# Attention over two layers on Trainium2: scores that stay in PSUM, turned value products, and loads moved on the SyncE queue

## The chip, the cores and the metric

One Trainium2 chip, eight cores, each with two of the sixteen batch entries; the cores exchange nothing. The metric is device time in microseconds (us) of the slowest core. Engines are named as the profile names them: PE (TensorE), DVE (VectorE), ACT (ScalarE), POOL (GpSimd), SP (SyncE, which here only issues DMAs).

## The reference

Two layers, each a gated cross attention and a gated feed-forward part, on x of 100 x 128 per batch entry, with a context of 1444 x 128. Cut to what matters:

```python
x = x + tanh(g_xattn[0]) * L0_xattn(ctx, layernorm(x))   # 8 heads of 64; keys = LN(ctx) and 100 latents
x = x + tanh(g_ffn[0]) * tanh(layernorm(x) @ W @ A1 @ A2 + b)
x = x + tanh(g_xattn[1]) * L1_xattn(layernorm(x), ctx)   # 16 heads of 64; keys = ctx
x = x + tanh(g_ffn[1]) * L1_ffn(layernorm(x))            # 8 experts, top 2, 128 -> 512 -> 128

# each attention
sim = einsum('bhid,bhjd->bhij', q, k) * scale
attn = softmax(sim, axis=-1)
out = einsum('bhij,bhjd->bhid', attn, v) @ Wout
```

## The kernel before

The rows of an attention are pairs (head, query), 800 in layer 0 and 1600 in layer 1. They are cut into tiles of up to 128 rows. There are four jobs: jobs 0 and 1 are layer 0 of the two batch entries (7 tiles each, 1544 keys in 13 blocks of 128), jobs 2 and 3 are layer 1 (13 tiles each, 1444 keys in 12 blocks). So tiles run from 0 to 39, and a job begins at tile 0, 7, 14 and 27. The last tile of a layer 0 job has 32 rows, of a layer 1 job 64. Wq and Wk are multiplied together ahead ("folds", 12 of them, PE L566, into Amat), and so are Wv and Wout (Mmat), so the keys and the values of a job are both the context rows themselves. Every f32 operand of a large product is split into two f16 parts (hi and lo), and a product is three passes: hi*hi, lo*hi, hi*lo. XThi and XTlo hold the context with its columns on partitions (for scores), Xhi and Xlo the same context by rows (for values).

The main loop has one step for each tile g, and every engine has its own part of it:

- PE: `scores(g, c)` for four banks of 361 keys (L644 to L646), the pieces in FIRST, the transpose `Z` of the result of tile g-4 (L589), `values(g - 3)` (L664 to L666, 36 or 39 matmuls of 128 columns), then the pieces in MIDDLE and END.
- DVE: `copy_max` (L1064) copies the scores of a tile from PSUM into `prob` in SBUF, two halves of 722 columns, and takes their maximum with it; L1101 makes `negm`, the negative maximum of the row; then `prob_lo(g - 1)` (L1073: Plo = prob - Phi), `rinv_of(g - 1)` (L1080, L1083: 1 / sum), then the events of the step.
- ACT: Exp of `prob` in place (L841) with the row sum, the lower 768 columns of Phi (L830, `prob_hi`), the pieces' copies, and Zs (L855), the values' result by 1 / sum.
- POOL: the upper columns of Phi (L546), small events, and then POOL_WORK[g]: work on the context (`ctx_norm` L448, `affine` L455 and L456, `ctx_lo` L472), `x_split` (L481, L482: raw context into Xhi and Xlo for layer 1), `w_split` (L491 to L493: one expert weight of 128 x 512 into hi and lo).
- SP: SP_WORK[g], then `turn_prob(g)` (L395): two DMA transposes that turn Phi and Plo into PThi and PTlo, of which there are two buffers, so that it waits until the values of tile g-2 are done. SP_WORK holds `again` (L366: the raw context once more), `turn_rows` (L376: Xhi to XThi for layer 1) and `weights` (L384: an expert weight).

The order on each engine is written out by hand in tables (FIRST, EARLY, MIDDLE, END, POOL_WORK, SP_WORK). A queue is served in order, so an instruction that waits holds all that stand behind it. Pieces share one PSUM bank, `side`, and are chained: PE begins a piece only when the copy of the one before is done. Pieces are named Q (queries of four heads through Amat, copied by ACT L784 and subtracted by DVE L996), X (context columns of job 1), fold, O (the output product of a job), T, F, H, R (the rest of the layer). After tile 39 stands TAIL: 16 units of the experts (`gu`, `down`) with the last pieces between them. Ahead of tile 0 stands a prologue that normalises the context (DVE L1195) and turns it on PE.

## Time and profile before

| what | us |
|---|---|
| median of 3 runs | 329.29 |
| lowest and highest run | 328.45, 331.89 |
| the profiled execution's own time | 329.11 |
| its span (first to last instruction, slowest core, 7) | 327.2 |
| PE, DVE, ACT, POOL busy in that span | 268.5, 239.2, 174.9, 169.0 |

The profile is one execution, taken on core 7; the other cores span 324.1 to 327.1 us. A busy figure is a sum over the whole span, in which stages follow each other with different limits, so the stages have to be read apart. The granted clock is a share of TensorE's full 2.4 GHz. The DMA share is the mean busy share of 16 DMA engines.

### The profile page before, as it was taken

How to read it: one execution, taken by the hardware profiler on the slowest of the kernel's cores; microseconds unless marked ns; L12 is line 12 of the kernel's file. 1: busy time of each engine (PE TensorE's matmuls, PEld its weight loads, DVE VectorE, ACT ScalarE, POOL GpSimd, SP SyncE). 2: the span in 40 equal slices, each digit the busy share in tenths (PEclk: the TensorE clock that was granted, in tenths of full speed). 3: DMA queues.
4: the chain of work that ended last, by engine and by line, in shares of the span. 5: the costliest groups of instructions: out<-in, count | busy, mean ns of one | idle time of the engine just before them, and what ended most of it. 6: DMA issues, size and time to landing. Idle time of an engine off the chain costs nothing.

```text
span 327.2 us, 7773 instructions; the slowest of 8 cores (324.1 to 327.2 us)
## 1 busy us (share of the span) xinstructions
PE 268.5 (82%) x2998; PEld 222.6 (68%) x2998; DVE 239.2 (73%) x557; ACT 174.9 (53%) x375; POOL 169.0 (52%) x199
## 2 busy tenths in 40 slices
PE   6786398749999466699979999999796988799994
PEld 5654276646778355387757787877685766789993
DVE  3689966875468545389997787786696997428995
ACT  1448426546464253276645657665365557445684
POOL 5496952480435022346774657577547568003434
PEclk9559569987799959599999999999997999999999
DMA  7973549850184999829999999999997998800000
GB/s 168 297 278 60 113 126 162 156 104 9 20 123 87 141 170 283 205 64 196 173 189 216 188 207 204 168 184 183 199 151 180 164 196 150 120 2 3 3 4 13
DMA packets 133118, 46.31 MB, mean 142 GB/s; under 512 B 128030, under 2 KB 128602, under 8 KB 132954
## 3 DMA queue, kind: packets, MB, share of 16 engines
q1 hardware_dynamic: 132650, 45.03, 72.3%
q10 hardware_dynamic: 432, 0.79, 0.9%
q8 instruction: 24, 0.39, 0.5%
q14 instruction: 12, 0.10, 0.1%
HBM read 13.82 MB, written 0.10 MB: 43 GB/s over the span
## 4 chain that ended last, share of the span: by engine, by line
PE 28%; DVE 14%; issue 8%; DMA 8%; ACT 4%; SPq 3%; POOL 1%; POOLq 0%; DVEq 0%
DMA PThi<-Phi 5%; DVE prob L1064 5%; PE vbank L664 4%; PE vbank L665 4%; PE vbank L666 4%; DMA PTlo<-Plo 3%; DVE Plo L1073 3%; PE score L644 3%; PE side L609 3%; PE score L645 2%; PE score L646 2%; SPq L376 2%; DVE first_raw L1146 2%; PE side L566 1%; PE side L589 1%
## 5 line engine op out<-in xcount | busy, mean ns | idle before, releaser
L1064 DVE TENSOR_SCALAR_CACHE_REDUCE prob<-score 128x722 f32<-128x722 f32 (+4 forms) x94 | 73.2, 808 | 25.6 <-PE score L646 24.6
L664 PE MATMUL vbank<-Xhi,PThi 128*128 128x128 f16 (+2 forms) x494 | 89.5, 225 | 2.6 <-DMA PTlo<-Plo 2.5
L546 POOL CAST Phi<-prob 128x768 f16<-128x768 f32 (+3 forms) x40 | 37.7, 943 | 100.4 <-ACT prob L841 84.1
L665 PE MATMUL vbank<-Xlo,PThi 128*128 128x128 f16 (+2 forms) x494 | 89.2, 225 | 0.0
L666 PE MATMUL vbank<-Xhi,PTlo 128*128 128x128 f16 (+2 forms) x494 | 89.0, 225 | 0.0
L1073 DVE TENSOR_TENSOR Plo<-prob,Phi 128x1536 f16<-128x1536 f32 (+3 forms) x40 | 78.5, 1963 | 7.4 <-DMA PTlo<-Plo 6.5
L841 ACT ACTIVATE prob<-prob,negm 128x1444 f32<-128x1444 f32 (+4 forms) x54 | 65.0, 1204 | 35.2 <-DVE negm L1101 35.1
L644 PE MATMUL score<-XThi,QThi 128*128 128x361 f16 (+4 forms) x174 | 57.5, 330 | 5.9 <-DVE QTlo L996 5.9
L645 PE MATMUL score<-XTlo,QThi 128*128 128x361 f16 (+4 forms) x174 | 57.0, 327 | 0.0
L646 PE MATMUL score<-XThi,QTlo 128*128 128x361 f16 (+4 forms) x174 | 56.3, 329 | 0.0
L664 PEld LDWEIGHTS vbank<-Xhi,PThi 128*128 128x128 f16 (+2 forms) x494 | 50.4, 102 | 4.2 <-issue 3.2
L665 PEld LDWEIGHTS vbank<-Xlo,PThi 128*128 128x128 f16 (+2 forms) x494 | 50.3, 102 | 0.3
L666 PEld LDWEIGHTS vbank<-Xhi,PTlo 128*128 128x128 f16 (+2 forms) x494 | 50.3, 102 | 0.0
L830 ACT ACTIVATE Phi<-prob 128x768 f16<-128x768 f32 (+2 forms) x40 | 33.7, 843 | 16.9 <-issue 13.5
L782 ACT ACTIVATE ZT<-side 128x128 f32<-128x128 f32 (+2 forms) x40 | 10.8, 271 | 37.9 <-PE side L589 37.9
L493 POOL TENSOR_TENSOR space<-wraw,space 128x512 f16<-128x512 f32 x24 | 29.2, 1215 | 2.0
L644 PEld LDWEIGHTS score<-XThi,QThi 128*128 128x128 f16 (+2 forms) x174 | 18.4, 106 | 16.8 <-DVE QTlo L996 6.1
L589 PE MATMUL side<-ident,Zs 128*128 128x128 f32 (+2 forms) x40 | 12.4, 310 | 18.0 <-ACT Zs L855 11.3
L646 PEld LDWEIGHTS score<-XThi,QTlo 128*128 128x128 f16 (+2 forms) x174 | 17.9, 103 | 10.7 <-issue 1.4
L645 PEld LDWEIGHTS score<-XTlo,QThi 128*128 128x128 f16 (+2 forms) x174 | 18.3, 105 | 9.2 <-issue 1.4
L589 PEld LDWEIGHTS side<-ident,Zs 128*128 128x128 f32 (+2 forms) x40 | 5.8, 145 | 25.0 <-issue 15.0
L523 POOL TENSOR_TENSOR coef<-coef,minus_half 100x1 f32<-100x1 f32 x16 | 8.8, 553 | 25.9 <-ACT coef L884 25.9
(176 smaller groups left out, 552.2 us busy)
## 6 DMA issues: line engine op xcount, KB each, us to landing
wraw<-in_experts SPq DMA_DIRECT2D x24, 256.0 KB, 3.2
wraw<-in_folds SPq DMA_DIRECT2D x1, 2048.0 KB, 15.2
first_raw<-in_ctx_main SPq DMA_DIRECT2D x2, 704.0 KB
wraw<-in_folds SPq DMA_DIRECT2D x2, 512.0 KB, 10.2
rest_params<-in_rest_params SPq DMA_DIRECT2D x1, 708.0 KB, 16.4
space<-in_ctx_main SPq DMA_DIRECT2D x1, 704.0 KB
PThi<-Phi SPq DMA_TRANSPOSE x40, 4.0
PTlo<-Plo SPq DMA_TRANSPOSE x40, 4.4
```

The source lines that it names most:

```text
L493: g_.tensor_tensor(wTlo[:, e, k, :], wstage[:, s, :], wThi[:, e, k, :], ALU.subtract).then_inc(S["w_split"], 1)
L546: g_.tensor_copy(Phi[:r, h, cols], prob[:r, h, cols]).then_inc(S["hi_pool"], 1)
L644: mm(out, qh, XThi[:, b, s], start=True, stop=False)
L645: mm(out, qh, XTlo[:, b, s], start=False, stop=False)
L646: last = mm(out, ql, XThi[:, b, s], start=False, stop=True)
L664: mm(out, ph, Xhi[:, b, kt, :], start=(kt == 0), stop=False)
L665: mm(out, ph, Xlo[:, b, kt, :], start=False, stop=False)
L666: last = mm(out, pl, Xhi[:, b, kt, :], start=False, stop=final)
L830: fn(Phi[:r, h, 0:HALF], prob[:r, h, 0:HALF], ACT.Copy).then_inc(S["hi_act"], 1)
L841: last = fn(prob[:r, h, cols], prob[:r, h, cols], ACT.Exp, bias=negm[:r, h:h + 1], accum_out=lsum[:r, h, s:s + 1])
L1064: return v.tensor_scalar(out, banks, 1.0, None, ALU.mult, ALU.max, accum_out=mx[:r, g % 2, part:part + 1])
L1073: v.tensor_tensor(Plo[:r, h, cols], prob[:r, h, cols], Phi[:r, h, cols], ALU.subtract).then_inc(S["lo_ready"], 1)
```

## The change

- Scores stay in PSUM. Six of eight banks hold them (`banks`). A layer 0 tile is two parts of 772 columns in three slots of two banks; a layer 1 tile is one part of 1444 columns in three banks, of two such sets. DVE's `reduce_max` reads PSUM and writes the maximum alone (in layer 1 it gives `negm` at once), and Exp reads PSUM and writes `prob`. A bank comes free when Exp is done, not when DVE has copied.
- The inverse sum is made by DVE in the same step, behind Exp (two small operations, the sum scaled by 1 / 2^14), and Phi and Plo are already multiplied by it. Phi therefore waits for `rinv_ready` instead of `exp_done`.
- Values are turned: the context rows are the stationary operand and the probabilities move, so PE writes Z transposed. The pieces Z and the copies Zs are gone; `turned_values` on ACT copies the bank to ZT, between Exp and Phi, and `values(n)` waits for that copy of tile n-1.
- PThi and PTlo have three buffers (the third in `wraw`).
- Layer 0's rows Xhi and Xlo come from XThi and XTlo by four DMA transposes (`turn_back`) instead of POOL's affine and `ctx_lo` and ACT's `values_hi`. `ctx_norm` is cut into three chunks.
- POOL runs POOL_WORK[g] ahead of its half of Phi(g). The halves are 832 columns for ACT and 712 or 612 for POOL.
- On SP the loads stand behind `turn_prob` of their step (LOADS), one expert weight a step; each `turn_rows` is split over two steps, 11 and 12, 20 and 21.
- Pieces are placed anew: folds 4 to 11 in END of steps 6, 7, 8, 9, 12, 15, 21, 24, Q(1,1) in step 8, O in FIRST.

```diff
-first(2, ("fold", 3))
+first(1, ("fold", 3))
-end(6, ("Q", 1, 1))
-middle(7, ("fold", 4))
...
-middle(27, ("fold", 11))
-for _b, _q in ((0, (14, 15, 19)), (1, (21, 22, 23))):
+for _k, _g in enumerate((6, 7, 8, 9, 12, 15, 21, 24)):
+    end(_g, ("fold", 4 + _k))
+middle(8, ("Q", 1, 1))
+for _b, _q in ((0, (14, 16, 19)), (1, (21, 22, 23))):
...
-SP_WORK[9] += [("turn_rows", 2)]
-SP_WORK[11] += [("again", 1)] + [("weights", _n) for _n in range(4)]
...
+LOADS[12] += [("again", 1)]
+    LOADS[_g - 2].append(("weights", _n))
...
             for n in range(NT):
                 for kind, *args in SP_WORK[n]:
-                    loads[kind](*args)
+                    turns[kind](*args)
                 turn_prob(n)
+                for kind, *args in LOADS[n]:
+                    turns[kind](*args)
...
# SP, turn_prob(n)
-                if n >= 2:
-                    sp.wait_ge(S["v_ready"], n - 1)
+                if n >= SLOTS:
+                    sp.wait_ge(S["v_ready"], n - SLOTS + 1)
...
# POOL
-                pool.wait_ge(S["exp_done"], n + 1)
+                pool.wait_ge(S["rinv_ready"], n + 1)
-                g_.tensor_copy(Phi[:r, h, cols], prob[:r, h, cols]).then_inc(S["hi_pool"], 1)
+                g_.tensor_scalar(Phi[:r, h, cols], prob[:r, h, cols], rinv[:r, h:h + 1], None, ALU.mult).then_inc(S["hi_pool"], 1)
             for g in range(NT):
+                for kind, *args in POOL_WORK[g]:
+                    work[kind](*args)
                 prob_hi(g)
                 for e in events_of(g):
                     event(e)
-                for kind, *args in POOL_WORK[g]:
-                    work[kind](*args)
...
# PE, scores(g)
+                for part in range(job.parts):
+                    if job.lat and PART[g] + part >= 3:
+                        pe.wait_ge(S["exp_done"], PART[g] + part - 2)
+                    elif not job.lat:
+                        pe.wait_ge(S["exp_done"], PART[g - 1])
...
# PE, values(n)
+                if n:
+                    pe.wait_ge(S["zt_done"], n)
-                    mm(out, ph, Xhi[:, b, kt, :], start=(kt == 0), stop=False)
-                    mm(out, ph, Xlo[:, b, kt, :], start=False, stop=False)
-                    last = mm(out, pl, Xhi[:, b, kt, :], start=False, stop=final)
+                    mm(out, Xhi[:k, b, kt, :], ph, start=(kt == 0), stop=False)
+                    mm(out, Xhi[:k, b, kt, :], pl, start=False, stop=False)
+                    last = mm(out, Xlo[:k, b, kt, :], ph, start=False, stop=final)
...
# ACT, step(g)
-                        last = fn(prob[:r, h, cols], prob[:r, h, cols], ACT.Exp, bias=negm[:r, h:h + 1],
-                                  accum_out=lsum[:r, h, s:s + 1])
-                    last.then_inc(S["exp_done"], 1)
-                    prob_hi(g)
+                        fn(prob[:r, h, key:key + width], flat[:r, base:base + width], ACT.Exp, bias=negm[:r, h:h + 1],
+                           accum_out=lsum[:r, h, part:part + 1]).then_inc(S["exp_done"], 1)
+                if 0 <= g - 3:
+                    turned_values(g - 3)
+                if g < NT:
+                    prob_hi(g)
...
# DVE, step(g)
-                    copy_max(g, score[:r, 0:2, 0:CH], slice(0, 2 * CH), 0).then_inc(S["score_copied"], 1)
...
+                        if job.lat:
+                            v.reduce_max(mx[:r, h, part:part + 1], scores, AX.X).then_inc(S["max_ready"], 1)
+                        else:
+                            v.reduce_max(negm[:r, h:h + 1], scores, AX.X, negate=True).then_inc(S["negm_ready"], 1)
...
                 if 1 <= g <= NT:
                     prob_lo(g - 1)
-                    rinv_of(g - 1)
-                for e in EARLY[g]:
+                if g < NT:
+                    rinv_of(g)
+                for e in FIRST[g] + EARLY[g]:
                     event(e)
```

How the order on SP's queue moves, from `turn_prob(10)` to `turn_prob(12)` and the load behind it. Before (L395 is turn_prob, L366 and L367 are again, L384 is weights):

```order
L395 DMA_TRANSPOSE PThi<-Phi 128x13x128
L395 DMA_TRANSPOSE PTlo<-Plo 128x13x128
L366 DMA first_raw<-in_ctx_main 128x1408
L367 DMA first_raw<-in_ctx_tail 36x128
L384 DMA wraw<-in_experts 128x512 x4
L395 DMA_TRANSPOSE PThi<-Phi 128x13x128
L395 DMA_TRANSPOSE PTlo<-Plo 128x13x128
L384 DMA wraw<-in_experts 128x512
```

And now (L408 is turn_prob, L395 turn_rows, L416 and L417 again, L425 weights; `pt_first` holds two of the three buffers, `wraw` the third; the piece begins with turn_prob(10)):

```order
L408 DMA_TRANSPOSE pt_first<-Phi 128x13x128
L408 DMA_TRANSPOSE pt_first<-Plo 128x13x128
L425 DMA wraw<-in_experts 128x512
L395 DMA_TRANSPOSE XThi<-Xhi 128x12x128
L408 DMA_TRANSPOSE wraw<-Phi 128x13x128
L408 DMA_TRANSPOSE wraw<-Plo 128x13x128
L425 DMA wraw<-in_experts 128x512
L395 DMA_TRANSPOSE XTlo<-Xlo 128x12x128
L408 DMA_TRANSPOSE pt_first<-Phi 128x13x128
L408 DMA_TRANSPOSE pt_first<-Plo 128x13x128
L416 DMA first_raw<-in_ctx_main 128x1408
L417 DMA first_raw<-in_ctx_tail 36x128
```

Before, `again` and four weights stand in one piece between turn_prob(10) and turn_prob(11); now one load stands between two tiles, each half of `turn_rows` ahead of a tile of its own, and `again` behind turn_prob(12).

The order on POOL at the tiles 13 to 15. Before, a tile's half of Phi (L546) stands ahead of the `w_split` of the same step (L491 to L493):

```order
L546 CAST Phi<-prob 32x896
L491 TENSOR_SCALAR wraw<-wraw 128x512
L492 CAST space<-wraw 128x512
L493 TENSOR_TENSOR space<-wraw,space 128x512
L546 CAST Phi<-prob 128x768
L491 TENSOR_SCALAR wraw<-wraw 128x512
L492 CAST space<-wraw 128x512
L493 TENSOR_TENSOR space<-wraw,space 128x512
```

Now the `w_split` (L505 to L507) of a step stands ahead of the half of Phi (L557), beginning at the same tile, 13:

```order
L505 TENSOR_SCALAR wraw<-wraw 128x512
L506 CAST space<-wraw 128x512
L507 TENSOR_TENSOR space<-wraw,space 128x512
L557 TENSOR_SCALAR Phi<-prob,rinv 32x712
L505 TENSOR_SCALAR wraw<-wraw 128x512
L506 CAST space<-wraw 128x512
L507 TENSOR_TENSOR space<-wraw,space 128x512
L557 TENSOR_SCALAR Phi<-prob,rinv 128x612
```

The half of Phi of a tile has changed places with the three operations on a weight, which wait for that weight's load.

## Rows read from the trace of the kernel before

**Rows 1.** Windows, core 7: us, busy us of PE, PEld, DVE, ACT, POOL; clock; DMA share; GB/s

```profile
24.90:66.00 41.10, 29.48 (x272) 22.85 (x271) 33.59 (x89) 22.62 (x46) 23.51 (x14) 0.83 0.63 123
66.00:138.90 72.90, 53.05 (x495) 42.17 (x493) 43.15 (x93) 32.13 (x68) 26.71 (x24) 0.84 0.66 128
138.90:274.60 135.70, 123.78 (x1390) 101.20 (x1388) 112.24 (x222) 80.87 (x142) 86.10 (x101) 0.99 1.00 178
274.60:327.20 52.60, 44.06 (x764) 41.62 (x760) 34.44 (x96) 30.43 (x101) 16.71 (x28) 1.00 0.19 31
110.00:116.00 6.00, 0.00 (x0) 0.00 (x0) 1.23 (x7) 0.32 (x1) 0.28 (x1) 0.93 1.09 209
```

**Rows 2.** Timeline of DVE: start, us, line, operation: maxima of tiles 7, 12, 25, 30

```profile
78.99 0.16 DVE L1101 TENSOR_REDUCE negm<-mx 128x1 f32<-128x3 f32 x1
...
111.11 0.16 DVE L1101 TENSOR_REDUCE negm<-mx 128x1 f32<-128x3 f32 x1
...
199.68 0.15 DVE L1101 TENSOR_REDUCE negm<-mx 128x1 f32<-128x2 f32 x1
...
224.10 0.16 DVE L1101 TENSOR_REDUCE negm<-mx 128x1 f32<-128x2 f32 x1
```

**Rows 3.** Timeline of SP's queue and of DVE, the end of layer 0

```profile
111.20 1.92 SPq L395 DMA_TRANSPOSE PThi<-Phi  x1
...
120.97 2.36 SPq L384 DMA_DIRECT2D wraw<-in_experts  x4
...
117.81 1.89 DVE L1073 TENSOR_TENSOR Plo<-prob,Phi 128x1664 f16<-128x1664 f32 x1 [6.54 <-DMA PTlo<-Plo]
```

**Rows 4.** Timeline of POOL and DVE, where both work at once

```profile
66.34 4.94 POOL L456 TENSOR_TENSOR space<-space,norm_params 128x1536 f32<-128x1536 f32 x1
...
67.93 3.37 DVE L1080 TENSOR_TENSOR lall<-lsum 128x1 f32<-128x1 f32 x1
...
154.09 2.61 DVE L1073 TENSOR_TENSOR Plo<-prob,Phi 128x1536 f16<-128x1536 f32 x1
```

**Rows 5.** One line's instructions, ns min/median/max: the first normalising

```profile
L1195 DVE TENSOR_SCALAR first_raw<-first_raw,mv,rstd_k x8: 340/354/1416, 14.1 to 17.3; 128x128 f32<-128x128 f32 x8
```

**Rows 6.** Groups by line and form: xcount | busy, mean ns | idle before, releaser

```profile
L1064 DVE TENSOR_SCALAR_CACHE_REDUCE prob<-score 128x722 f32<-128x722 f32 x72 | 63.6, 906 | 23.9 <-PE score L646 23.3
...
L841 ACT ACTIVATE prob<-prob,negm 128x1444 f32<-128x1444 f32 x36 | 53.9, 1498 | 32.5 <-DVE negm L1101 32.5
...
L1073 DVE TENSOR_TENSOR Plo<-prob,Phi 128x1536 f16<-128x1536 f32 x24 | 47.0, 1957 | 0.8 <-POOL Phi L546 0.8
...
L493 POOL TENSOR_TENSOR space<-wraw,space 128x512 f16<-128x512 f32 x24 | 29.2, 1215 | 2.0
...
L491 POOL TENSOR_SCALAR wraw<-wraw 128x512 f32<-128x512 f32 x24 | 16.1, 672 | 4.9 <-DMA wraw<-in_experts 4.9
...
L492 POOL CAST space<-wraw 128x512 f16<-128x512 f32 x24 | 14.7, 612 | 1.5
...
L566 PE MATMUL side<-wraw 64*128 64x128 f32 x80 | 12.5, 300 | 6.8 <-DVE QTlo L996 5.5 <-ACT Amat L765 1.3
...
L589 PE MATMUL side<-ident,Zs 128*128 128x128 f32 x36 | 11.4, 318 | 16.8 <-ACT Zs L855 10.0 <-DVE XTlo L977 3.3 <-DVE QTlo L996 1.4
```

**Rows 7.** Timeline of DVE and ACT, steps 22 and 23

```profile
184.26 0.16 DVE L1101 TENSOR_REDUCE negm<-mx 128x1 f32<-128x2 f32 x1
...
186.07 0.84 ACT L830 ACTIVATE Phi<-prob 128x768 f16<-128x768 f32 x1
...
187.34 0.57 DVE L996 TENSOR_TENSOR QTlo<-side,QThi 128x400 f16<-128x400 f32 x1 [1.14 <-ACT QThi L784]
...
189.60 0.15 DVE L1101 TENSOR_REDUCE negm<-mx 128x1 f32<-128x2 f32 x1
```

**Rows 8.** SP's waits (us in total, times, longest); the expert loads to landing

```profile
SPq L395 <- PE vbank L666: 52.7, 27, 7.9
wraw<-in_experts SPq DMA_DIRECT2D x24, 256.0 KB, 3.2
```

422 lines of the change are left out of this document (195 added, 227 removed).

## The prediction

> **What bounds the kernel now.** I read the windows first, cut where the maxima of tiles 0, 6, 14 and 39 begin, because one share of busy time hides stages with different limits [rows 1]. Four numbers are to be seen: tiles 0 to 6 take 41.1 us, 6 to 14 take 72.9, 14 to 39 take 135.7 and the tail 52.6; what lies ahead of tile 0 is 24.9. Layer 1 is full: in 135.7 us PE is busy 123.8, DVE 112.2, and the DMA engines' share is 1.00. The second half of layer 0 is not: PE 53.1 of 72.9, DVE 43.2, at a clock of 0.84. That is 9.1 us a tile against 5.4 in layer 1, for 8% more keys. So holes are there, and I then read the timeline for what ended them. The tail is PE's (44.1 of 52.6), at full clock.
>
> Two holes carry most. The first is between tiles 6 and 7: 66.0 to 78.99 [rows 1, 2]. POOL works on the context there for 4.94 us, and DVE's addition of two columns takes 3.37 us beside it [rows 4]; the queries of the next job wait behind both. The second follows tile 12's maximum at 111.11 [rows 2]: DVE stands 6.54 us for a PTlo transpose, while PE is busy 0.00 us from 110 to 116 and the DMA share is 1.09 [rows 1, 3]. SP's queue shows why: the tile's own transpose is issued at 111.20 only, behind the two of `turn_rows`, and at 120.97 four expert loads, themselves behind 704 KB of context, again stand ahead of the next pair [rows 3]. From 111.1 to 138.9, two tiles took 27.8 us. Next I read the groups by form, for durations, and one step of layer 1 with a Q piece in it, for its chain [rows 6, 7].
>
> **The change part by part.** The sum is made on the profiled execution, 329.1 us with a span of 327.2, 0.2 below the median 329.3.
>
> *A, ahead of tile 0.* The normalising on DVE has eight operations, of median 0.354 us but up to 1.42, from 14.1 to 17.3 and the last one's duration [rows 5], about 4.6 us, where eight medians are 2.8. POOL's affine, which is removed, runs beside it. I take -1.5 (bounds 0 and -1.8).
>
> *B, tiles 0 to 6, six intervals.* Added on the path: the sum and the reciprocal now stand between Exp and Phi, 0.35 us (each is near the 0.16 of a one-column operation [rows 2]), and ACT's half of Phi grows by 64 columns, some 0.1; six times that is 2.7. The first three steps put chunks of statistics into DVE's queue behind a reciprocal that waits for Exp: 1.1 more. The shorter reduction is worth nothing here, since the path is ACT's. The two small operations read SBUF and can be caught behind POOL's, as L1080 was for 3.37 [rows 4]; of that I take none, because the affine that caught it goes. `turn_back` puts two transposes ahead of tile 0's own on SP; values begin three steps later, so that cover holds, and without it they cost the 1.92 us of such an issue each [rows 3]. +3.8 (bounds 0 and +7).
>
> *C, tiles 6 to 14.* The affine and its block of DVE are gone, and Q(1,1) moves to step 8: the interval of 13.0 becomes 9.2, -3.8. Five others (32.1 in all [rows 2]) get a fold each at END (1.25 us of PE: 12.5 by 10 folds, 8 matmuls each [rows 6]) and lose others: -0.2. Tiles 12 to 14: the rows' transposes, the context and the four loads no longer stand together ahead of a tile's own pair, and three PT buffers take away part of the 52.7 us in which SP waited for values [rows 8]. I put 8.9 and 8.2 for them, the mean of this stage (9.1) less the slow clock's part, against 27.8: -10.7. The two `turn_back` transposes of this stage, on SP ahead of tiles 6 and 7, find the DMA engines at a share of 0.66 [rows 1] and are put at nothing; unhidden they are 1.92 each. Sum -14.7 (bounds -6, if half of the second hole comes back, and -22, if the stage runs like B at 6.9 a tile).
>
> *D, layer 1, 25 intervals of 5.43.* DVE's reduction of 1444 columns in one piece against two copies of 0.906 [rows 6] and a small maximum: 1.66 for 1.97 (an estimate: 722 columns take 0.906 and 3 columns 0.16, so 1.04 ns a column, and 0.906 + 722 x 1.04 ns = 1.66 [rows 2, 6]). Plo keeps 1.96, on 1444 instead of 1536 columns: 1.8. DVE has 0.4 less to do, PE loses a 0.32 transpose [rows 6] and no longer waits for a copy to free a bank. But the loops get longer. (1) A step with a Q piece: now maximum to maximum is 5.34 (184.26 to 189.60), through Phi at 186.07, QThi behind it and QTlo at 187.34 to 187.91, then the maxima, two by 0.906 [rows 6, 7]. QThi goes behind Phi, and Phi behind the reciprocal: +0.5, less 0.3 from the reduction; with the ZT copy between Exp and Phi, +0.26. Five of them: +1.3. (2) Step 21 has Q and a fold: the fold on PE waits for QTlo (some 4.0 after the maximum), then 1.25 for the fold, 2.0 of scores, 1.66: 8.8 for 5.35, +3.4. (3) Some thirteen plain steps with a `w_split`: 199.68 to 224.10 is 24.42 for five, 4.88 each [rows 2]. POOL now takes the weight ahead of its half of Phi. The loop over two steps is Plo 1.8, a transpose's issue 1.9 [rows 3], the load from issue to landing 3.2 [rows 8], three operations 2.5 (0.67, 0.61, 1.22 [rows 6]), a half of Phi 0.8 [rows 7]: 10.2, and with some 0.2 between them 5.2 a step. +3.9 (0.3 x 13). (4) O goes to FIRST, ahead of values: its step has less on its end, -0.8 (between 0 and -1.6). (5) Two folds of 1.25 leave layer 1, three quarters of it exposed: -1.8. A new wait, ACT's ZT copy of tile g-3, stands ahead of Phi(g): it waits for values that PE runs right behind scores(g). Those end 2.0 us after the scores, and Exp 3.2 after them (1.66, and 1.50 [rows 6]), so I put it at nothing; where a fold or O stands ahead of the values, Phi and all behind it are up to 1.2 late. The mirror of it, values(n) behind the ZT copy of n-1, is a step old by then. Sum +6.0 (bounds: -14, if every plain step falls to DVE's own 4.2 and the Q steps gain; +20, in rival 1).
>
> *E, tail.* Four transposes of 0.32 less on PE, part of it hidden: -1.0.
>
> Sum: -1.5 + 3.8 - 14.7 + 6.0 - 1.0 = -7.4, so 321.7; I say 321.5.
>
> One rule is worth weighing. Row: Plo beside POOL's operations takes up to 2.61 us where the mean is 1.96, and L1080 took 3.37 beside a POOL operation of 4.94 [rows 4, 6]. The Trainium skill, page "SBUF — State Buffer", section "Who interferes with whom", says that a DVE instruction with two SBUF inputs contends with a GpSimd one that reads SBUF, and that one of them fully blocks; the rows agree. By that rule Plo's 1.8 and POOL's operations (2.5, and Phi's 0.8) share one resource: 5.1 us a step, and no gain in plain steps; without it they could reach 4.2.
>
> **The rivals.**
>
> *R1, slower: POOL's queue, at `w_split` ahead of Phi.* If a load lands late, the wait for it now holds Phi, and with Phi both transposes, Plo and the values. By the loop in (3), one us more of landing costs half a us in each of 22 steps. Extra landing of 0.7 us eats the forecast's 7.4; from there the change loses. In layer 1 a step moves a load of 256 KB and two transposes, and the DMA share is already 1.00 [rows 1], where the issue-to-landing median is 3.2 [rows 8]; at the 209 GB/s of 110 to 116, one load of 0.26 MB more ahead of it is 1.3 us, which makes 1.3 x 0.5 x 22 = +14.3, 336. For it: before, POOL did idle 4.9 us at such a load [rows 6]. Against it: the loads go out two steps ahead, one at a time.
>
> *R2, much faster: layer 1 runs at its engines' sums.* With scores double buffered, PE may run ahead, and a tile has 4.6 of PE with all pieces (123.8 / 25 less the 0.32) and, without events, 3.9 to 4.2 of DVE (1.66, 1.8 to 1.96, and small ones). Thirteen steps by 0.7 less than before are -9.1 in place of +3.9: D is then -7, and the time 309. For it: the copies and a bank's release go, and three PT buffers cut SP's 52.7 us. Against it: the shared reads above, and the DMA share of 1.00.
>
> *R3, no change: the holes come back elsewhere.* Four more DMA transposes stand in layer 0, weights begin at step 10, and the side bank's chain still goes through Q, fold and Exp's queue. If C keeps 7.4 of the 14.7, and the rest is as forecast: 329.
>
> **How the numbers follow.** Forecast 0.42, R1 0.20, R2 0.20, R3 0.18. A measurement of this kernel tells about 1% from no change. Faster by over 1% (below 326.0): most of the forecast's and all of R2's: 0.38 + 0.20 + 0.04 of R3 = 0.62. Within 1%: 0.03 + 0.11 + 0.01 = 0.15. Slower: 0.01 + 0.03 + 0.19 = 0.23. The range for 8 in 10 goes from R2's 309 less one, 308, to 337, which takes in R1 at the price named. The forecast's own range is 315 to 328.
>
> **What would show each step right or wrong.** A: the normalising's maximum near its median. B: maxima of tiles 0 to 6 apart by 44.9 in place of 41.1. C: maximum 6 to 14 in 58.2; no PE hole over 4 us near tile 12. D: from 14 to 39 in 141.7, 8.8 at step 21, plain steps at 5.2 with POOL's wait ended by the expert load. If POOL's idle before the weight's first operation is long and Phi follows late, R1 holds; if plain steps are under 4.6, R2; if C stays above 65, R3. The forecast is wrong altogether if the clock in layer 1 falls below 0.95, for which nothing in the rows speaks.

## The result, and the profile after

The changed kernel is slower: 346.56 us (median of 4 runs, 345.88 to 348.14) against 330.59 for the kernel before on the same chip (4 runs), a ratio of 1.049 with a 95% interval of 1.040 to 1.058. The forecast was 321.5 us, with a range up to 337, and the chance of a slower result was put at 0.23. A program on all eight cores has a second, slower state, in which the cores of one die show a lower granted clock: every median, ratio and stage below is of executions outside it, and no stages are read of e2_cast and e6_act, whose profiled executions were in it.

The profiled execution of the changed kernel spans 345.3 us against 327.2. I cut it at the same four places as before, the maxima of tiles 0, 6, 14 and 39. These are the windows, with the columns of [rows 1] (core 3):

```profile
22.20:65.00 42.80, 30.47 (x269) 20.81 (x268) 31.12 (x69) 21.72 (x41) 24.40 (x15) 0.88 0.89 137
65.00:126.00 61.00, 47.34 (x447) 36.17 (x448) 36.69 (x62) 29.57 (x59) 31.50 (x20) 0.86 0.82 146
126.00:291.10 165.10, 133.79 (x1315) 97.52 (x1313) 105.12 (x144) 74.17 (x116) 118.60 (x102) 0.87 0.83 153
291.10:345.30 54.20, 47.85 (x732) 45.82 (x729) 36.34 (x97) 29.66 (x97) 17.78 (x27) 0.78 0.22 36
```

| stage | before | forecast change | after | measured change |
|---|---|---|---|---|
| A, ahead of tile 0 | 24.9 | -1.5 | 22.2 | -2.7 |
| B, tiles 0 to 6 | 41.1 | +3.8 | 42.8 | +1.7 |
| C, tiles 6 to 14 | 73.0 | -14.7 | 61.0 | -12.0 |
| D, tiles 14 to 39 | 135.6 | +6.0 | 165.2 | +29.5 |
| E, tail | 52.6 | -1.0 | 54.2 | +1.6 |
| span | 327.2 | -7.4 | 345.3 | +18.1 |

The marks of the two kernels differ a little. Before, the mark of a maximum is L1101, which stands behind the two copies; in layer 1 of the changed kernel it is L1088, the reduction of 1.66 us itself, so that it stands some 1.5 us earlier in its step. With the same mark in both, C would be -10.5 and the tail +0.1; A, B, D and the span do not depend on it.

A, B and C went the way that was forecast. Layer 1 (D) carries the miss: it went the same way, by five times as much. In its window POOL is busy 118.6 us of 165.1, where it was 86.1 of 135.7 [rows 1]; DVE is busy less than before, 105.1 for 112.2. The DMA share fell from 1.00 to 0.83. PE is busy 133.8 us for 123.8, at a granted clock of 0.87 for 0.99, but that is a smaller share of a longer window. So POOL is the engine whose share grew, from 0.63 to 0.72, and nothing else filled up.

The groups by form of the changed kernel, which answer to [rows 6] (xcount, then busy and mean ns, then idle before and its releaser):

```profile
L1063 DVE SCALAR_TENSOR_TENSOR Plo<-prob,rinv,Phi 128x1444 f16<-128x1444 f32 x24 | 43.8, 1826 | 22.8 <-issue 14.7 <-POOL Phi L557 8.0
L557 POOL TENSOR_SCALAR Phi<-prob,rinv 128x612 f16<-128x612 f32 x24 | 43.5, 1813 | 8.1 <-DVE rinv L1076 8.1
...
L1088 DVE TENSOR_REDUCE negm<-banks 128x1 f32<-128x1444 f32 x24 | 39.7, 1656 | 14.9 <-PE banks L653 14.6
...
L507 POOL TENSOR_TENSOR space<-wraw,space 128x512 f16<-128x512 f32 x24 | 29.4, 1223 | 2.1
...
L505 POOL TENSOR_SCALAR wraw<-wraw 128x512 f32<-128x512 f32 x24 | 20.7, 864 | 41.0 <-DMA wraw<-in_experts 40.9
L506 POOL CAST space<-wraw 128x512 f16<-128x512 f32 x24 | 18.5, 772 | 1.6
...
L1177 DVE TENSOR_SCALAR first_raw<-first_raw,mv,rstd_k 128x128 f32<-128x128 f32 x8 | 2.4, 367 | 0.1
```

Plo's 1.83 us and the reduction's 1.66 are what the prediction put (1.8, 1.66), and the first normalising is at 0.367 us on average (one of its eight had taken 1.42 [rows 5]). POOL's half of Phi is not: 1.81 us for 612 columns, where the prediction's loop had 0.8. The next rows are POOL's waits in the changed kernel (us in total, times, longest):

```profile
POOL Phi L557 <- DVE rinv L1076: 52.9, 13, 8.9
POOL wraw L505 <- DMA wraw<-in_experts: 40.9, 21, 5.0
```

Before, POOL idled 4.9 us at such a load [rows 6]; now it is 40.9 us, over 21 tiles, with Phi queued behind it. The timeline of a plain step of the changed kernel shows the loop (DVE, then SP's queue, then POOL, then DVE again):

```profile
207.57 1.72 DVE L1063 SCALAR_TENSOR_TENSOR Plo<-prob,rinv,Phi 128x1444 f16<-128x1444 f32 x1 [2.46 <-issue]
...
209.32 1.47 SPq L408 DMA_TRANSPOSE pt_first<-Plo  x1
210.84 1.07 SPq L425 DMA_DIRECT2D wraw<-in_experts  x1
...
214.80 0.96 POOL L505 TENSOR_SCALAR wraw<-wraw 128x512 f32<-128x512 f32 x1 [1.33 <-DMA wraw<-in_experts]
215.83 0.61 POOL L506 CAST space<-wraw 128x512 f16<-128x512 f32 x1
216.52 1.15 POOL L507 TENSOR_TENSOR space<-wraw,space 128x512 f16<-128x512 f32 x1
217.65 1.81 POOL L557 TENSOR_SCALAR Phi<-prob,rinv 128x612 f16<-128x612 f32 x1
...
219.55 1.73 DVE L1063 SCALAR_TENSOR_TENSOR Plo<-prob,rinv,Phi 128x1444 f16<-128x1444 f32 x1 [2.46 <-issue]
```

Plo of a tile begins at 207.57. Its transpose goes out at 209.32, when Plo is done. The expert load behind it on SP goes out at 210.84. It lands just ahead of 214.80, where POOL starts on that weight. POOL's three operations end at 217.65, and Phi of the tile two later takes until 219.46. Its Plo begins at 219.55. That is 11.98 us for two tiles, and the maxima from tile 25 to 30 of this kernel are indeed 5.99 to 6.00 apart, five in a row, where they were 4.88 on average [rows 2].

The granted clock has to be looked at, since it fell in layer 1. These windows of the changed kernel are the five steps of 6.0 and the rest of layer 1 on core 3, then the same five steps and the tail on core 0:

```profile
197.50:227.40 29.90, 22.30 (x247) 15.59 (x245) 17.48 (x20) 13.97 (x21) 22.94 (x20) 1.00 0.91 161
227.40:291.10 63.70, 51.10 (x467) 36.04 (x466) 39.41 (x62) 26.15 (x40) 46.49 (x42) 0.75 0.80 147
```

```profile
195.80:225.80 30.00, 23.60 (x236) 16.64 (x234) 17.55 (x22) 14.05 (x21) 24.71 (x21) 0.91 0.85 163
289.80:340.20 50.40, 43.94 (x752) 40.87 (x750) 35.96 (x97) 29.19 (x97) 17.22 (x27) 0.97 0.21 35
```

The five steps take 6.0 us each at a clock of 1.00 and at 0.91 alike, so the clock does not set them. Over all of layer 1 the eight cores need 160.6 to 166.6 us at clocks of 0.87 to 0.92, where the kernel before needs 135.6, and the longest is not the one with the lowest clock. In the tail it does count: core 3, at 0.78, takes 54.2 us with PE busy 47.9, and core 0, at 0.97, takes 50.4 with PE busy 43.9.

### The profile page after: what moved, and what is told of

The parts are those of the page before. It is cut to its first block, busy times and chain, and to the rows that moved or that the text cites. A ratio compares the mean times of both kernels' runs of the same rounds, so it can differ in the third digit from the quotient of the medians.

```text
span 345.3 us, 7205 instructions; the slowest of 8 cores (334.3 to 345.3 us)
## 1 busy us (share of the span) xinstructions
PE 276.3 (80%) x2838; PEld 214.5 (62%) x2838; DVE 222.5 (64%) x423; ACT 162.8 (47%) x329; POOL 200.8 (58%) x193
## 4 chain that ended last, share of the span: by engine, by line
PE 34%; DVE 18%; DMA 15%; POOL 14%; issue 8%; ACT 6%; SPq 4%; POOLq 0%; ACTq 0%; DVEq 0%
DMA wraw<-in_experts 11%; DVE Plo L1063 7%; DVE mx L1086 5%; POOL Phi L557 4%; SPq L408 4%; PE banks L651 3%; POOL wraw L505 3%; PE banks L673 3%; PE banks L652 3%; PE banks L653 3%; POOL space L507 3%; POOL space L506 3%; PE banks L675 3%; PE banks L674 3%; DMA first_raw<-in_ctx_main 3%
## 5 line engine op out<-in xcount | busy, mean ns | idle before, releaser
L557 POOL TENSOR_SCALAR Phi<-prob,rinv 128x612 f16<-128x612 f32 (+3 forms) x40 | 76.0, 1900 | 52.9 <-DVE rinv L1076 52.9
L853 ACT ACTIVATE prob<-banks,negm 128x772 f32<-128x772 f32 (+3 forms) x54 | 63.1, 1171 | 76.2 <-DVE negm L1088 45.7
L1063 DVE SCALAR_TENSOR_TENSOR Plo<-prob,rinv,Phi 128x1444 f16<-128x1444 f32 (+3 forms) x40 | 75.0, 1874 | 26.5 <-issue 17.2
L673 PE MATMUL banks<-pt_first,Xhi 128*128 128x128 f16 (+3 forms) x334 | 62.8, 230 | 6.7 <-DMA pt_first<-Plo 3.4
L674 PE MATMUL banks<-pt_first,Xhi 128*128 128x128 f16 (+3 forms) x334 | 62.6, 229 | 0.0
L675 PE MATMUL banks<-pt_first,Xlo 128*128 128x128 f16 (+3 forms) x334 | 62.6, 229 | 0.0
L651 PE MATMUL banks<-XThi,QThi 128*128 128x512 f16 (+4 forms) x134 | 51.6, 385 | 4.2 <-ACT prob L853 3.0
L1088 DVE TENSOR_REDUCE negm<-banks 128x1 f32<-128x1444 f32 (+1 forms) x26 | 43.0, 1654 | 14.9 <-PE banks L653 14.6
L652 PE MATMUL banks<-XTlo,QThi 128*128 128x512 f16 (+4 forms) x134 | 51.1, 382 | 0.0
L653 PE MATMUL banks<-XThi,QTlo 128*128 128x512 f16 (+4 forms) x134 | 50.8, 379 | 0.0
L505 POOL TENSOR_SCALAR wraw<-wraw 128x512 f32<-128x512 f32 x24 | 20.7, 864 | 41.0 <-DMA wraw<-in_experts 40.9
L673 PEld LDWEIGHTS banks<-pt_first,Xhi 128*128 128x128 f16 (+1 forms) x334 | 34.5, 105 | 12.7 <-ACT ZT L830 5.3
L674 PEld LDWEIGHTS banks<-pt_first,Xhi 128*128 128x128 f16 (+1 forms) x334 | 34.7, 105 | 1.2 <-issue 0.2
L673 PE MATMUL banks<-wraw,Xhi 128*128 128x128 f16 (+4 forms) x160 | 30.3, 230 | 1.4 <-ACT ZT L830 1.4
L507 POOL TENSOR_TENSOR space<-wraw,space 128x512 f16<-128x512 f32 x24 | 29.4, 1223 | 2.1
L674 PE MATMUL banks<-wraw,Xhi 128*128 128x128 f16 (+4 forms) x160 | 30.2, 230 | 0.0
```

Of the source, the lines that this page charges most:

```text
L507: g_.tensor_tensor(wTlo[:, e, k, :], wstage[:, s, :], wThi[:, e, k, :], ALU.subtract).then_inc(S["w_split"], 1)
L557: g_.tensor_scalar(Phi[:r, h, cols], prob[:r, h, cols], rinv[:r, h:h + 1], None, ALU.mult).then_inc(S["hi_pool"], 1)
L651: mm(out, qh, XThi[:, b, s], start=True, stop=False)
L652: mm(out, qh, XTlo[:, b, s], start=False, stop=False)
L653: last = mm(out, ql, XThi[:, b, s], start=False, stop=True)
L673: mm(out, Xhi[:k, b, kt, :], ph, start=(kt == 0), stop=False)
```

## The experiments

Theories after the first look: T1, the wait for a late load and the splitting stand ahead of Phi on POOL (the order). T2, POOL's operation for Phi itself is too long (the form). T3, something else of the rebuild (turned values, scores held in PSUM, the third buffer). Runs that were made together share a chip with runs of the kernel before; each ratio is against those, so that ratios and not medians are compared across groups. Where there is no ratio, there were too few executions for one.

| run | POOL's work | Phi on POOL | other | median us | ratio (95%) |
|---|---|---|---|---|---|
| changed | ahead | scaled, 612 | | 346.56 | 1.049 (1.040 to 1.058) |
| e1_order | behind | scaled, 612 | | 336.30 | 1.023 (1.020 to 1.027) |
| e2_cast | ahead | cast, 612 | | 332.91 | 1.012 (1.006 to 1.018) |
| e3_both | behind | cast, 612 | | 316.6 | none (two runs, 315.02 and 318.13) |
| e4_early | ahead | scaled, 612 | loads a step earlier | 335.58 | 1.021 (1.018 to 1.025) |
| e5_share | behind | scaled, 356 | | 326.63 | 0.993 (0.990 to 0.995) |
| e6_act | any | none | all on ACT | 329.13 | none (one run) |
| b1_order | ahead | cast, 768 | kernel before | 329.74 | 1.002 (0.999 to 1.006) |
| b2_scaled | behind | scaled, 768 | kernel before | 358.26 | 1.089 (1.085 to 1.093) |
| e7_fold | behind | scaled, 356 | folds 10, 11 moved | 323.09 | 0.987 (0.976 to 0.999) |
| e8_tt | behind | two tensors, 612 | | 322.18 | 0.981 (0.978 to 0.985) |
| b3_sp | behind | cast, 768 | kernel before, SP's order | 319.13 | 0.972 (0.968 to 0.976) |
| e9_mix | behind | scaled, 228 | folds 10, 11 moved | 319.34 | 0.973 (0.970 to 0.976) |
| e10_all | behind | two tensors, 356 | folds 10, 11 moved | 318.33 | 0.969 (0.966 to 0.972) |
| e11_folds | behind | two tensors, 356 | also folds 4, 6 moved | 321.56 | 0.978 (0.975 to 0.981) |
| e12_tt_only | ahead | two tensors, 612 | | 340.69 | 1.036 (1.032 to 1.039) |
| e13_slots | behind | two tensors, 356 | folds moved, two PT buffers | 320.89 | 0.975 (0.972 to 0.978) |
| e14_tt_early | ahead | two tensors, 612 | loads a step earlier | 323.62 | 0.981 (0.972 to 0.990) |
| e15_all_early | behind | two tensors, 356 | as e10_all, loads a step earlier | 317.96 | 0.965 (0.956 to 0.974) |

### The order and the form, apart and together

e1_order puts POOL's work behind Phi again:

```diff
             for g in range(NT):
-                for kind, *args in POOL_WORK[g]:
-                    work[kind](*args)
                 prob_hi(g)
                 for e in events_of(g):
                     event(e)
+                for kind, *args in POOL_WORK[g]:
+                    work[kind](*args)
```

> POOL does its half of Phi and the step's events first and the context and weight work after them, as in the kernel before; all else is as changed. Theory T1 (the wait for a weight's load and 2.9 us of splitting stand ahead of Phi on POOL, and their loop of 11.98 us over two steps sets layer 1): the loop is cut, tiles 14 to 39 fall from 165 us to about 140, the whole to 318 to 324 us, about 0.97 of before. Rival T2 (the scaled Phi of 1.8 to 1.9 us on POOL, where the cast took 0.93, is what costs): the operation stays, so tiles 14 to 39 stay above 155 and the whole above 335. Rival T3 (neither: turned values, scores held in PSUM until Exp is done, or the third buffer cost the time): no change, 343 to 348.

Measured 336.3: tiles 14 to 39 in 153.6 us. T1 as the only cause falls, since it asked for 318 to 324; but 8.5 us of the loss are gone by the ratios, so T2 isn't the only one either, though the whole lies in its band. T3 asked for no change and falls as the account of the loss. The plain step of e1_order shows what took the loop's place, 5.6 us, all of it POOL's (POOL, then DVE's Plo beside it):

```profile
204.82 0.62 POOL L505 TENSOR_SCALAR wraw<-wraw 128x512 f32<-128x512 f32 x1
205.51 1.91 POOL L506 CAST space<-wraw 128x512 f16<-128x512 f32 x1
207.50 1.16 POOL L507 TENSOR_TENSOR space<-wraw,space 128x512 f16<-128x512 f32 x1
208.64 1.81 POOL L557 TENSOR_SCALAR Phi<-prob,rinv 64x612 f16<-64x612 f32 x1
...
204.94 2.01 DVE L1063 SCALAR_TENSOR_TENSOR Plo<-prob,rinv,Phi 128x1444 f16<-128x1444 f32 x1 [1.79 <-issue]
```

The four operations and their small gaps fill the step: 204.82 to 210.43, when the next one begins. The cast of the weight takes 1.91 us, not the 0.61 of [rows 6], because Plo runs beside it from 204.94 to 206.95. So POOL's queue was the bound once the wait for the load was gone: 4.2 us of its own and 1.3 us held back by Plo.

e2_cast leaves out the multiplication of POOL's columns. Plo, which is prob times the inverse sum less Phi, then carries the difference of those columns, so that the split into two parts has lost its use there; the run serves for the time alone. e3_both is both edits:

```diff
-                g_.tensor_scalar(Phi[:r, h, cols], prob[:r, h, cols], rinv[:r, h:h + 1], None, ALU.mult).then_inc(S["hi_pool"], 1)
+                g_.tensor_copy(Phi[:r, h, cols], prob[:r, h, cols]).then_inc(S["hi_pool"], 1)
```

> POOL's half of Phi is a plain cast, without the multiplication by the inverse sum (so the upper columns of Phi are left unscaled, which this run leaves out); the order is as changed. T1: the loop over two steps loses the 1.0 us by which the operation is longer, 0.5 us a step, about 10 to 14 us in all: 333 to 337. T2: the whole loss goes, 325 or less. T3: no change.

> Both edits together: Phi ahead of POOL's work, and as a plain cast that leaves out the scaling of the upper columns. T1: little below the order alone, since Phi is then no longer in the loop with the load: 1 to 5 us less, 315 to 321. T2: as the cast alone, 325 or less. T3: no change from the changed kernel.

Measured 332.9 for e2_cast, at the lower end of what T1 had, and 315.0 and 318.1 for the two runs of e3_both, in T1's band, though T2 allows them too. In e3_both's profile (the 315.0 run) tiles 14 to 39 take 140.6 us, and of the five steps from tile 25 to 30 four take 4.1 to 4.2 and one 5.9. The cast's row in it:

```profile
L557 POOL CAST Phi<-prob 128x612 f16<-128x612 f32 x24 | 16.7, 694 | 47.7 <-DVE rinv L1076 47.7
```

It takes 0.69 us for the same 612 columns for which the scaled form takes 1.81.

e4_early moves only the loads, from two steps ahead of their use to three:

```diff
-    LOADS[_g - 2].append(("weights", _n))
+    LOADS[_g - 3].append(("weights", _n))
```

> Each expert load goes out one step earlier on SP, three steps ahead of its use in place of two; POOL's order and operation are as changed. T1, in the form that the late load closes the loop: POOL's 41 us of waiting for loads goes, the loop falls to what stands on POOL and DVE in one step (2.9 + 1.8 + Plo's 1.7 under shared reads is 5.0 to 5.5), so the whole falls to 328 to 336. If the loads' own landing is not in the loop (T2, T3): no change, 343 to 348.

Measured 335.6, the upper end of what T1 had. The plain steps are 5.6, the same as in e1_order: with the load early, POOL is full here too, by the same sum. The floor of 5.0 to 5.5 was put a little low.

### The form in the kernel before, and the order in it

b2_scaled gives the kernel before the scaled operation, with a column of ones, and nothing else; b1_order gives it the order and nothing else (the loop of `e1_order`'s diff, turned round):

```diff
-                g_.tensor_copy(Phi[:r, h, cols], prob[:r, h, cols]).then_inc(S["hi_pool"], 1)
+                g_.tensor_scalar(Phi[:r, h, cols], prob[:r, h, cols], lower[:r, 1, 0:1], None, ALU.mult).then_inc(S["hi_pool"], 1)
```

> The kernel before, with POOL's cast of 768 (896) columns replaced by a multiplication with a column of ones, the form of operation that the changed kernel has; nothing else is different. T12: it takes about 2.2 (2.5) us in place of 0.93, POOL's sum with Plo's hold reaches 5.9 us a step, and layer 1 is 12 to 22 us longer: 340 to 352. Rival: the width and the form do not matter here, since before had 44 us of slack on POOL: 329 to 333.

> The kernel before, with POOL's work of a step ahead of its half of Phi and of its events, the order that the changed kernel has. Its loads are issued four weights ahead, and its cast takes 0.93 us. T12: the order costs only where the load is late or POOL is full; 2.5 + 0.93 us of POOL in steps of 4.9 is neither, so within 3 us of before in layer 1, with a loss near the context work of layer 0 (4 to 10 us, where affine and its 8 us stand ahead of a Phi). Rival: the order alone is worth 10 us or more in layer 1, whatever the load.

b2_scaled is at 358.3 us, 29 us above the kernel before and beyond the 340 to 352 expected. Two of its groups by form, and then POOL's timeline from one tile to the next:

```profile
L546 POOL TENSOR_SCALAR Phi<-prob,lower 128x768 f16<-128x768 f32 x24 | 54.0, 2249 | 15.4 <-ACT prob L841 11.6 <-issue 3.8
...
L492 POOL CAST space<-wraw 128x512 f16<-128x512 f32 x24 | 28.7, 1194 | 1.6
```

```profile
204.60 2.20 POOL L546 TENSOR_SCALAR Phi<-prob,lower 128x768 f16<-128x768 f32 x1
206.78 0.62 POOL L491 TENSOR_SCALAR wraw<-wraw 128x512 f32<-128x512 f32 x1
207.46 2.01 POOL L492 CAST space<-wraw 128x512 f16<-128x512 f32 x1
209.55 1.16 POOL L493 TENSOR_TENSOR space<-wraw,space 128x512 f16<-128x512 f32 x1
210.68 2.20 POOL L546 TENSOR_SCALAR Phi<-prob,lower 128x768 f16<-128x768 f32 x1
```

The row of the kernel before that answers to the first group:

```profile
L546 POOL CAST Phi<-prob 128x768 f16<-128x768 f32 x24 | 22.3, 930 | 44.5 <-ACT prob L841 42.8 <-issue 1.7
```

The operation grew from 0.93 to 2.25 us, and the cast of the weight behind it from 0.61 [rows 6] to 1.19 on average, held by Plo as in e1_order. Layer 1 is 157.1 us, 21.4 more. The timeline shows why: where a weight is split, POOL now goes from one tile to the next without a gap, 6.1 us a tile, where steps took 4.88 [rows 2]. The 44.5 us for which POOL was idle ahead of its Phi held less room than the longer operation and the longer cast take. Part of the excess is elsewhere (C +4.7), and it was not followed.

b1_order is at 1.002: the order costs nothing there in sum. Its layer 1 is 134.7 us against 135.6, its tiles 0 to 6 are 4.9 us longer and tiles 6 to 14 2.0 shorter. So the order is harmless in layer 1 of that kernel, where loads go out four weights ahead and the operation is the cast.

### How wide, and which form

e5_share and e9_mix cut POOL's share (each with the order of e1_order; e9_mix with the folds of e7_fold too), e8_tt changes the form at the full share:

```diff
-HALF = 832
+HALF = 1088
...
# e9_mix: HALF = 1216
# e8_tt, with HALF = 832
-                g_.tensor_scalar(Phi[:r, h, cols], prob[:r, h, cols], rinv[:r, h:h + 1], None, ALU.mult).then_inc(S["hi_pool"], 1)
+                g_.tensor_tensor(Phi[:r, h, cols], prob[:r, h, cols], rinv[:r, h:h + 1].to_broadcast([r, cols.stop - cols.start]), ALU.mult).then_inc(S["hi_pool"], 1)
```

> POOL's work behind Phi, as in e1_order, and POOL's share of Phi cut from 612 (712) to 356 (456) columns, ACT's widened to 1088. The theory by now, T12: in layer 1 POOL and DVE share a resource, and the sum of POOL's four operations (1.81 scaled, 0.62, 0.61, 1.16) and the 1.3 us for which Plo holds one of them back is the 5.6 us of e1_order's plain steps. The scaled operation falls to about 1.15 us, so plain steps fall to 4.9 and the whole to 322 to 327. Rival: the multiplication costs a fixed sum whatever its width (1.7 or more at 356 columns): 333 to 337. Rival T3, the turned values or the third buffer: 336, no change from e1_order.

> As e1_order, with POOL's multiplication written as an operation on two tensors, the inverse sum repeated along the columns, in place of the one with a column operand. If the price belongs to the column operand's form, it takes about 1.4 us for 612 columns (1.16 us for 512 in the weights' subtraction) and the whole is 329 to 332. Rival: any multiplication of f32 on POOL to f16 costs 2.5 ns a column, 1.8 us: 335 to 337, as e1_order.

> As e7_fold, with POOL's share cut further to 228 (328) columns and ACT's at 1216: POOL's operation 0.87 us by the slope of 2.5 ns a column from 356 to 612, ACT's 1.31. POOL's sum then is 0.87 + 0.62 + 0.61 + 1.16 + 1.3 = 4.6 a step, plain steps 4.6 for 5.0, and the whole 2 to 5 us below e7_fold: 318 to 321. Rival: ACT's longer operation is on the path by then and takes it back: the same as e7_fold within 1.

The rows of e5_share, e9_mix and e8_tt for POOL's operation, in this order:

```profile
L557 POOL TENSOR_SCALAR Phi<-prob,rinv 128x356 f16<-128x356 f32 x24 | 28.3, 1177 | 41.3 <-DVE rinv L1076 41.3
```

```profile
L557 POOL TENSOR_SCALAR Phi<-prob,rinv 128x228 f16<-128x228 f32 x24 | 20.6, 857 | 42.0 <-DVE rinv L1076 42.0
```

```profile
L557 POOL TENSOR_TENSOR Phi<-prob,rinv 128x612 f16<-128x612 f32 x24 | 29.0, 1207 | 44.9 <-DVE rinv L1076 44.9
```

The scaled form costs 2.5 ns a column: 0.857 us at 228, 1.177 at 356, 1.813 at 612. The same product of two tensors, the column repeated, takes 1.21 us at 612, so it is the form with the column operand that is dear, not the multiplication. The times follow: 326.6 (as expected), 319.3 (as expected, with the folds), and 322.2 for e8_tt, better than the 329 to 332 expected, because the operation took 1.21 and not 1.4.

e6_act gives POOL nothing of Phi (ACT's operation over all columns; the waits for POOL's half are gone with it):

> POOL has no half of Phi at all, ACT makes all 1444 (1544) columns in one operation of about 1.6 us by its slope. POOL then has only its work on the context and the weights, whose order no longer matters. T12: POOL leaves the path, plain steps of layer 1 are at PE's and DVE's 4.2 to 4.5, the whole 313 to 320, faster than before. Rival A (ACT becomes the bound: 1.65 of Exp, 0.27 of ZT, 1.6 of Phi and the queries in one queue): plain steps near 5, 325 to 332. Rival T3: above 335.

It is inconclusive: there is one run, at 329.1, in the band of rival A, where ACT becomes the bound, and a single run does not show that. ACT's operation took 1.50 us, for about 1.6 expected. Why it isn't near e9_mix stays open.

### The order again, with the form mended

e12_tt_only is the changed kernel with e8_tt's form alone; e14_tt_early adds e4_early's loads; e15_all_early adds them to e10_all:

> The changed kernel with the two-tensor form alone; POOL's work stays ahead of Phi, the shares as changed. What the order costs when the operation is not the slow one: by the loop over two steps, 12.0 less 0.6 is 5.7 a step and the whole 336 to 340; by e2_cast against e3_both (where the order was worth 10 to 15 us with the cast) 333 to 338. Rival: with the faster form the order costs nothing, as in the kernel before (b1_order): 320 to 325.

> As e12_tt_only (POOL's work ahead of Phi, the two-tensor form), with each expert load one step earlier on SP. If the order costs 19 us there only because the load it waits for is late, POOL's 59 us of waiting for loads shrinks and the whole comes near e8_tt: 322 to 327. If the order costs by itself, since 2.4 us of splitting stand ahead of Phi on a path that has no slack: 336 to 342.

> As e10_all, with each expert load one step earlier. POOL waits only 1.5 us for loads in e10_all, so an earlier load has nothing to give: within 1.5 us of 318.9. Rival: the load's place on SP still matters to the transposes: 3 us or more either way.

e12_tt_only is at 340.7, a little above what was expected, and e14_tt_early at 323.6, as expected for a cost that is the late load's. The order costs 18 us in the one (ratios 1.036 and, for e8_tt, 0.981), and in the other nothing that can be told (0.981 both; the interval of e14_tt_early is 3 us to either side). POOL's waits in e12_tt_only and then in e14_tt_early:

```profile
POOL Phi L557 <- DVE rinv L1076: 63.6, 14, 10.3
POOL wraw L505 <- DMA wraw<-in_experts: 58.9, 24, 6.3
```

```profile
POOL Phi L557 <- DVE rinv L1076: 105.1, 29, 9.9
```

The 58.9 us of waiting for loads, in all 24 tiles with a weight, are gone with loads one step earlier (no such wait is left among the listed ones), and POOL waits for the reciprocal instead. The two profiled executions differ by 17.2 us: 9.7 in layer 1, 5.4 in tiles 6 to 14, and 3.8 in the tail, where the slowest core of e12_tt_only had a granted clock of 0.78 and that of e14_tt_early 0.98. So the order costs through the late load, to within 3 us; with the scaled form e4_early against e1_order says the same (1.021 and 1.023). It fits b1_order too. e15_all_early is the control: with the order mended, the earlier load gives 1.2 us by the ratios, within the bound and not told from nothing.

### Where layer 0's gain came from

b3_sp is the kernel before with the changed kernel's order on SP:

```diff
-SP_WORK[2] += [("again", 0)]
-SP_WORK[9] += [("turn_rows", 2)]
-SP_WORK[11] += [("again", 1)] + [("weights", _n) for _n in range(4)]
-SP_WORK[18] += [("turn_rows", 3)]
+for _j, _g in ((2, 11), (3, 20)):
+    for _k in range(2):
+        SP_WORK[_g + _k] += [("turn_rows", _j, _k)]
+LOADS = [[] for _ in range(NT)]
+LOADS[2] += [("again", 0)]
+LOADS[12] += [("again", 1)]
...
-    if _n + 4 < WPIECES:
-        SP_WORK[_g].append(("weights", _n + 4))
+    LOADS[_g - 2].append(("weights", _n))
...
                 turn_prob(n)
+                for kind, *args in LOADS[n]:
+                    loads[kind](*args)
```

> The kernel before, with SP's order of the changed one alone: each turn_rows in two halves at steps 11 and 12 (20 and 21), the second context load behind turn_prob(12), one expert load a step behind turn_prob. Theory: the gain of 12 us that the changed kernel has between tiles 6 and 14 is this order's, so tiles 6 to 14 fall from 73 to about 63, layer 1 by 2 more at tile 19, with the casts of 0.93 us on POOL behind nothing: 317 to 322. Rival: the gain came from the third buffer, from scores in PSUM or from the affine that is gone, and this order alone gives under 3 us: 326 to 330. It could also cost in layer 1, where loads then go out two steps ahead, not four: up to 3 us.

319.1 us, ratio 0.972: as expected in the whole. Tiles 6 to 14 take 61.2 us for 73.0; layer 1 takes 138.2 for 135.6, where 2 us less had been hoped for and up to 3 more allowed. SP's queue in b3_sp, which answers to [rows 3]:

```profile
111.68 1.06 SPq L386 DMA_DIRECT2D wraw<-in_experts  x1
112.84 1.51 SPq L378 DMA_TRANSPOSE XThi<-Xhi  x1
114.45 1.86 SPq L397 DMA_TRANSPOSE PThi<-Phi  x1
116.37 2.02 SPq L397 DMA_TRANSPOSE PTlo<-Plo  x1
118.44 1.00 SPq L386 DMA_DIRECT2D wraw<-in_experts  x1
119.49 1.35 SPq L378 DMA_TRANSPOSE XTlo<-Xlo  x1
121.92 1.51 SPq L397 DMA_TRANSPOSE PThi<-Phi  x1
```

The rows' transposes (L378) and the first loads (L386) now stand singly between the pairs for Phi and Plo (L397); tile 12 to 14 take 15.4 us, where they took 27.8. All that the changed kernel gained between tiles 6 and 14, and more with the same mark in both (11.8 against 10.5 us), can be had by this order alone.

### Folds and the third buffer

e7_fold moves the last two folds; e10_all is e7_fold in the two-tensor form; e11_folds moves folds 4 and 6 too; e13_slots sets `SLOTS = 2` in e10_all:

```diff
-for _k, _g in enumerate((6, 7, 8, 9, 12, 15, 21, 24)):
+for _k, _g in enumerate((6, 7, 8, 9, 12, 15, 24, 25)):
...
# e11_folds: (7, 7, 9, 9, 12, 15, 24, 25)
```

> As e5_share (POOL's work behind Phi, POOL's share 356 columns), and the last two folds moved from steps 21 and 24, the first of them behind a Q piece, to steps 24 and 25, which have none. The term of 3.4 us that the prediction gave to Q and fold in one step says that the interval at step 22 (10.7 us in e5_share) falls to 5.8 and the one at 25 grows by about 1: 322 to 324. Rival: the fold hides in neither place, or moves the hole with it: 326 to 328, no change.

> The three edits that paid, together: POOL's work behind Phi, the multiplication in the two-tensor form (356 columns, 0.71 us by e8_tt's slope of 1.97 ns a column), and the last two folds at steps 24 and 25. POOL's sum with Plo's hold is then 4.4 us a step, plain steps 4.2 to 4.4, layer 1 135 or less, the whole 312 to 317: below both kernels and below b3_sp. Rival: PE and DMA bound layer 1 by then, and the form's gain is spent: 319 to 322.

> As e10_all, and in layer 0 the folds 4 and 6 also moved away from the steps that have a Q piece (from 6 to 7 and from 8 to 9). If a fold behind a Q costs some 3 us wherever it is, tiles 6 to 14 lose 3 to 6 us: 308 to 313. Rival: in layer 0 the path runs through ACT and the reciprocal, and a step with two folds costs what the other gains: within 1.5 us of e10_all.

> As e10_all, with two PT buffers in place of three, so that SP waits for the values of tile g-2 as before. If the third buffer is part of the gain: 4 to 10 us more than e10_all. Rival: SP's wait was covered, and the third buffer is worth nothing: within 1.5 us of e10_all.

e7_fold: 323.1, the interval at the fold fell from 10.7 to 5.8 us, as expected. e10_all: 318.3, not the 312 to 317 expected but close under the rival's 319 to 322. Its windows from tile 14 (in e10_all the maximum of tile 14 is at 126.8, that of tile 39 at 266.7):

```profile
126.80:266.70 139.90, 125.75 (x1288) 92.39 (x1287) 107.74 (x144) 78.44 (x116) 88.12 (x100) 0.95 0.98 185
266.70:317.70 51.00, 43.27 (x760) 40.38 (x757) 35.99 (x97) 29.93 (x98) 17.05 (x29) 0.99 0.23 35
```

PE is busy 126 of 140 us in layer 1, DVE 107; the tail, at a clock of 0.99, takes 51.0 us. e11_folds was a miss for both expectations: by the ratios it is 3.1 us slower than e10_all, and tiles 6 to 14 take 64.2 us for 61.5, so two folds in a step cost more than the others gained. e13_slots is 2.0 us above e10_all by the ratios: the third buffer is worth little there, between the two expectations.

## Why the prediction was wrong, point by point

**The step that failed** is term (3) of part D, the plain steps with a `w_split`, "some thirteen" of them at 5.2 us. The loop was the right one; it is to be seen row by row above. Its sizes were wrong, that of POOL's half of Phi by the most. Beside it, D had no term for what a late Phi does in the steps with events. The loop:

| part of the loop | forecast | measured |
|---|---|---|
| Plo, to its transpose's issue | 1.8 | 1.75 |
| that issue, to the load's | 1.9 | 1.52 |
| load, issue to POOL's start | 3.2 | 3.96 |
| three operations on the weight | 2.5 | 2.85 |
| half of Phi, to the next Plo | 0.8 | 1.90 |
| two tiles | 10.2 (10.4 with gaps) | 11.98 |

1. *The form of Phi on POOL.* The prediction took 0.8 us from a row of ACT's half [rows 7], about what a cast takes on POOL (0.69 us at 612 columns in e3_both), and gave it no bound of its own. The trace of before has no row of POOL multiplying by a column and writing f16; the nearest rows of POOL go from the cast to the subtraction of two tensors, 1.22 us for 512 columns [rows 6], and the upper end, some 1.5 us for 612, would have put the loop at 5.5 a step and layer 1 at about +11, which is still far from +29.5. That the form costs this much is shown by b2_scaled (+29 us in the kernel before), by e8_tt against e1_order (-14 us by the ratios), and by the slope over three widths.
2. *The late load.* R1 named the place and the mechanism. It was given 0.20, because "the loads go out two steps ahead, one at a time" was taken as cover. In fact two steps ahead on SP, behind a transpose that waits for Plo, is the loop itself. Shown by e14_tt_early against e12_tt_only (-18 us) and by POOL's 58.9 us of waits.
3. *The two are one after the other.* By the ratios, with 1% being 3.3 us: with the load late, the form is worth 4 us (1.049 to 1.036; the interval of the first is 3 us to either side), and with POOL's order mended 14 (1.023 to 0.981). The order is worth 8 us with the slow form and 18 with the faster one (1.036 to 0.981). Mending the order or the load alone leaves POOL full: 5.6 us a step in both e1_order and e4_early.

**How much of D is that.** From maximum to maximum, after less before, the five steps from tile 25 to 30 make +5.5 of the +29.5, and the last two of layer 1 +4.1. Step 21, with Q and a fold, makes +4.4. Steps 16 and 19, with a Q, make +2.7 and +3.3, and steps 31 and 33, with events, +4.7 and +3.9. All others together make +0.8. (Step 16 has a Q that stood in step 15 before.) So the loop in its pure form is about a third of the loss of layer 1; the rest stands in steps with pieces and events. What belongs to POOL's queue in all of them is told by e8_tt, which has the same pieces in the same steps: its layer 1 is 146.2 us, 19.0 less than the changed kernel's. Of the 10.5 us that it still has over the kernel before, the place of the folds is some 4 (e7_fold), and e10_all, with all three edits, is still 4.3 above. No run takes that remainder apart.

**The other steps of D.** (2), Q and a fold in step 21, was forecast at 8.8 us and measured at 9.8; the mechanism is shown by e7_fold. (1), Q steps at 5.6: three of the five take 5.6 or 5.7, the other two 6.7 and 10.9. The parts that the prediction names for (1), 0.5 less 0.3 and 0.26, add up to 0.46 a step and not to the 0.26 that it used, which would be 1 us more in all. The large gaps at tiles with events were not foreseen. The maximum of tile 31 to that of tile 32 takes 10.7 us, where it took 6.0: DVE's Plo first, then the event, PE's transpose of its result and the scores behind that, and the next maximum (DVE, DVE, PE, DVE):

```profile
238.20 1.72 DVE L1063 SCALAR_TENSOR_TENSOR Plo<-prob,rinv,Phi 128x1444 f16<-128x1444 f32 x1 [2.13 <-POOL Phi L557]
...
240.69 0.46 DVE L965 TENSOR_SCALAR xq<-x,xmv 100x128 f32<-100x128 f32 x1
...
241.30 0.40 PE L604 MATMUL banks<-ident,xq 100*128 100x100 f32 x1 [5.47 <-DVE xq L965]
...
245.14 1.66 DVE L1088 TENSOR_REDUCE negm<-banks 128x1 f32<-128x1444 f32 x1 [3.99 <-PE banks L653]
```

Plo waited for POOL's Phi until 238.20; the event's last operation follows at 240.69, PE can begin the piece and the scores only at 241.30, and DVE then waits 3.99 us for the scores. So what POOL adds to Phi seems to come back once more wherever DVE's events feed PE ahead of the scores. This is read from the rows and not shown by a run: the same interval is 9.4 us in e8_tt and in e10_all, and 6.7 in e9_mix. What sets it was not settled.

**A** was forecast at -1.5 and is -2.7: the long instance of the normalising is gone (eight of 0.367 us), which goes with the affine's removal, though no run takes that alone; it does not explain all of -2.7. **B** was forecast at +3.8 and is +1.7: right in sign, too dear by half. **C** was -14.7 and is -12.0 (-10.5 with the same mark in both); that SP's order is enough for it is shown by b3_sp, and the share given to three buffers was small (2.0 us over the whole kernel, e13_slots). **E**: -1.0 forecast, +1.6 measured on core 3, at a granted clock of 0.78; core 0 of the same execution, at 0.97, has 50.4 us, 2.2 less than before. So the tail was lengthened by its clock and not by the change; why the clock was lower is not settled.

**The clock.** The prediction called itself wrong altogether if the clock in layer 1 fell below 0.95. It fell to 0.87. That sign misled: the five steps of 6.0 us stand at 1.00, and the rows above show the loss on cores with either clock. What the clock costs in the other steps of layer 1 is not told apart.

**The shared reads.** Blocking between Plo and POOL's reads is plain in e1_order: the cast of 0.61 us takes 1.91 beside Plo's 2.01. The Trainium skill, page "SBUF — State Buffer", section "Who interferes with whom", says that a DVE instruction with two SBUF inputs contends with a GpSimd one that reads SBUF, and that the contention is an exclusive lock; the trace agrees, with 1.3 us for which the cast is held. The prediction went further and made a sum of it, 5.1 us a step and no gain in plain steps, against R2. That did not come out: with Phi short and POOL's work behind it, the steps from tile 25 to 30 average 4.4 us in e10_all and in e3_both 4.5, where they were 4.88. R2 was right about the plain steps once POOL was mended; 309 was not reached, because the steps with pieces stayed long.

**The rivals.** R1's mechanism happened, in its place: Phi held behind a load. Its price did not. R1 took a load that lands 1.3 us later, by one more transfer ahead of it, but the median from issue to landing is 3.4 us where it was 3.2 [rows 8]; what closed the loop was the place of the load on SP and the length of POOL's operations. That its 336 lies nearer to 346.6 than the forecast does is in part luck. R2 and R3 did not happen. The statement in the last part, that long idle of POOL before the weight's first operation with Phi following late would mean R1, is what the profile shows: 40.9 us.

## What to carry to other kernels

Look up each operation that a change adds by engine and by form, and where the trace has no row of that form, bound it before using it: on a queue that everything waits for, one small operation of 1.81 us in place of 1.21 was worth 14 us here. When work is moved ahead of a critical operation on an in-order queue, follow its input back; if that input is issued behind something which waits for the critical operation, it is a loop. Issuing the input one step earlier and putting the work behind were equally good cures here (ratio 0.981 both). A change with several parts hides good ones: SP's order alone makes the kernel before 2.8% faster (b3_sp), and the changed kernel with POOL's form, share and order mended and its folds moved is at 0.969 (e10_all) and 0.965 (e15_all_early). Between 0.972 and 0.969 there is no difference that the intervals tell: all the rest of the rebuild, scores in PSUM, turned values and the third buffer, has given 1 to 2 us here.

## What the runs showed of the hardware that had not been expected

- POOL multiplying f32 by a column into f16 costs 2.5 ns a column (1.81 us at 612), the same product with the column repeated as a second tensor 1.21 us at 612 and 0.78 at 356 (e8_tt, e10_all), and the plain cast 0.69 us at 612 (e3_both).
- That a two-input form beats the form with a column operand on POOL was the largest surprise. The Trainium skill, page "GPSIMD Engine Reference", section "3.1 Elementwise — side-by-side cycle accounting", gives 4497 ns for a `tensor_tensor` of 2048 f32 columns, 2.2 ns a column; e8_tt's 1.21 us at 612 (2.0 ns a column by the same division) is in line with it.
- A cast of 128 x 512 on POOL of 0.61 us becomes 1.91 us when DVE's Plo starts beside it, and Plo itself 2.01 for 1.72 (e1_order, the changed kernel).
